# A decoder layer's prologue: x on a second queue in halves, queries' weights in four transfers, the sine later, four query products ahead of the first step

### Which function is being tuned?

```python
q = (x @ Wq).reshape(B, T, N_HEAD, HEAD_DIM).transpose(0, 2, 1, 3)
k = (x @ Wk).reshape(B, T, N_KV_HEAD, HEAD_DIM).transpose(0, 2, 1, 3)
v = (x @ Wv).reshape(B, T, N_KV_HEAD, HEAD_DIM).transpose(0, 2, 1, 3)
att = softmax(where(causal, q @ k.T * scale, -inf)); y = att @ v      # per head
x = layernorm(x + y @ Wo)
x = layernorm(x + cross_attention(x, ctx_512))
# feed-forward:
amp, ph = sigmoid(x @ amp_w + amp_b), tanh(x @ ph_w + ph_b) * pi
h = (cos(ph) + sin(ph)) * amp
for l in range(2):
    h = layer_norm(h + (h @ ent_w[l] + ent_b[l]) @ ent_pw[l] + ent_pb[l])
    mod = cos(phase[l]) + sin(phase[l])
    h = layer_norm(h + sum_p((h @ path_w[l][p] + path_b[l][p]) * mod[p]))
x = layernorm(x + h)
```

### What does the change do?

x of the first sequence is loaded by two transfers issued by ScalarE, the feature chunks 0 to 1 and 2 to 3, and is split half by half behind the keys' weights; the keys' product waits for each half by itself. The queries' weights are laid out in advance as four contiguous blocks of 256 KB, one for each group of heads, and loaded by four transfers, each with a semaphore of its own (shared with the feed-forward's, whose waits go from 16 to 32). The phases are loaded between the second and the third of them. Two pieces of the queries' weights instead of one are split ahead of the drain of sk 0. The sine stands behind the drain of sq 1 instead of sk 0. sq 3 goes from the first step into the prologue.

```diff
--- before.py
+++ after.py
@@ -263,7 +263,7 @@
         wo = {"self": "wo", "cross": "wout", None: None}[self.before]
         U, out = ("fu", None), [[], [], [], []]
         if own == "self":
-            out[0] += [("vt", 0), ("sq", 2), ("sq", 3)] if wo else [("sv", 1), ("sq", 3)]
+            out[0] += [("vt", 0), ("sq", 2), ("sq", 3)] if wo else [("sv", 1)]
             if after == "self" and wo:
                 out[1] += [("sk", 0), ("sv", 0)]
                 out[2] += [(wo, 0), ("sq", 0)]
@@ -340,7 +340,8 @@
 GATES = ("ph", "amp")
 BY_VECTOR = ("eb",)
 UNITS_OF_STEP = 3
-PROLOGUE = [("sk", 0), ("sq", 0), ("sq", 1), ("sq", 2)]
+PROLOGUE = [("sk", 0)] + [("sq", i) for i in range(NG)]
+SINE_BEHIND = ("sq", 1)
 SPLIT = ("sk", "sq", "ck", "cq", "x1t", "xt")
 STACKED = ("sk", "sq", "ck", "cq")
 P_BANKS = (3, 4)
@@ -555,7 +556,9 @@
     for n, width in (("w_k", KT * KV), ("w_q", KT * D), ("w_v", KT * KV), ("w_o", KT * D)):
         w_raw[n] = zone_raw[:, raw_at:raw_at + width]
         raw_at += width
-    s_wraw = {n: sem(f"s_raw_{n}") for n in w_raw}
+    s_wraw = {n: sem(f"s_raw_{n}") for n in w_raw if n != "w_q"}
+    s_wq = ffn.s_wraw
+    s_x0a, s_x0h, s_x0l = sem("s_x0a"), sem("s_x0h"), sem("s_x0l")
     PARKED = 2 + KT
     PARKING = [2 * 4 * D + 2 * D, 2 * 4 * D + 3 * D] + [KT * KV + n * D for n in range(KT)]
     PARKED_FREE = 2
@@ -583,9 +586,13 @@
         return tile.rearrange("p (k n) -> p k n", k=KT)[:, :, i * P:(i + 1) * P]
 
     def by_rows(n, off):
-        return [(n, [W(h, off + c, D) for h in range(2)], w_raw[n][:, c:c + D]) for c in range(0, w_raw[n].shape[1], D)]
-
-    SELF_PIECES = by_rows("w_k", OFF_K) + [("w_q", [by_columns(w_q[:, h, :], i) for h in range(2)], by_columns(w_raw["w_q"], i)) for i in range(KT)] + \
+        return [(s_wraw[n], [W(h, off + c, D) for h in range(2)], w_raw[n][:, c:c + D]) for c in range(0, w_raw[n].shape[1], D)]
+
+    def raw_query(i):
+
+        return w_raw["w_q"][:, i * D:(i + 1) * D]
+
+    SELF_PIECES = by_rows("w_k", OFF_K) + [(s_wq[i], [by_columns(w_q[:, h, :], i) for h in range(2)], raw_query(i).rearrange("p (k n) -> p k n", k=KT)) for i in range(KT)] + \
                   by_rows("w_v", OFF_V) + by_rows("w_o", OFF_WO)
     CROSS_PIECES = [("w_ckv", 0, OFF_CKV)] + [("w_cq", c, OFF_CQ + c * D) for c in range(KT)] + [("w_ckv", 1, OFF_CKV + D)] + \
                    [("w_cout", c, OFF_COUT + c * D) for c in range(KT)]
@@ -663,12 +670,17 @@
                 l, k = path_index(t)
                 q.dma_start(A["fd"][l, 1].rearrange("p k d -> k p d")[k], pair[:, 0, :]).then_inc(s_pst, 16)
 
-            q.dma_start(xT_raw, xT_of[0]).then_inc(s_xT, 16)
+            def load_query(i):
+                q.dma_start(raw_query(i), A["w_q"][i]).then_inc(s_wq[i], 16)
+
             load_weights("w_k")
-            load_weights("w_q")
+            load_query(0)
+            load_query(1)
             for l in range(NL):
                 rows = slice(l * WROWS, (l + 1) * WROWS)
                 q.dma_start(waves[rows, :].rearrange("r (w q) -> r w q", w=NP), A["phase"][l * NP * KT:(l + 1) * NP * KT, :].rearrange("(w k) (g q) -> (k g) w q", w=NP, q=WQ)).then_inc(s_phase, 16)
+            load_query(2)
+            load_query(3)
             load_weights("w_v")
             for l in range(NL):
                 q.dma_start(path_rows[l * WROWS:(l + 1) * WROWS, :].rearrange("r (w q) -> r w q", w=NP), A["path_b"][l].rearrange("w (r q) -> r w q", q=WQ)).then_inc(s_pb, 16)
@@ -720,6 +732,7 @@
             for name in PROLOGUE:
                 stack(pro, name)
                 if name[0] == "sk":
+                    wait_alone(q, s_x0l, 1, s_passed)
                     wait_alone(q, s_xs, 1, s_passed)
                     q.dma_start(xT_raw, xT_of[1]).then_inc(s_xT, 16)
 
@@ -973,8 +986,8 @@
             def weights(first, last):
                 for n in range(first, last):
                     if n < OUTPUTS:
-                        name, (to, _), src = SELF_PIECES[n]
-                        s.wait_ge(s_wraw[name], 16)
+                        s_raw, (to, _), src = SELF_PIECES[n]
+                        s.wait_ge(s_raw, 16)
                     else:
                         m = n - OUTPUTS
                         to, (src, s_home, value) = W(0, CROSS_PIECES[m][2], D), piece_home(m)
@@ -1047,18 +1060,24 @@
                 pr.drain(t_amp, ("amp", m), ffn.amplitude(s, m, pr.tile(t_amp, ("amp", m), banks)))
                 ffn.h0_hi(s, m, m + 1)
 
+            xT_of = A["xT"].rearrange("(k p) (b s) -> b p k s", p=P, b=B)
+            H = KT // 2
+            s.dma_start(xT_raw[:, 0:H, :], xT_of[0][:, 0:H, :]).then_inc(s_x0a, 16)
+            s.dma_start(xT_raw[:, H:KT, :], xT_of[0][:, H:KT, :]).then_inc(s_xT, 16)
+            weights(0, KEYS)
+            s.wait_ge(s_x0a, 16)
+            s.activation(xT[:, 0, 0, 0:H, :], xT_raw[:, 0:H, :], ACT.Copy).then_inc(s_x0h, 1)
             s.wait_ge(s_xT, 16)
-            s.activation(xT[:, 0, 0, :, :], xT_raw, ACT.Copy).then_inc(s_x0, 1)
-            weights(0, KEYS + 1)
+            s.activation(xT[:, 0, 0, H:KT, :], xT_raw[:, H:KT, :], ACT.Copy).then_inc(s_x0, 1)
+            weights(KEYS, KEYS + 2)
             for n, name in enumerate(PROLOGUE):
                 projection(pro, name)
-                weights(KEYS + 1 + n, min(KEYS + 2 + n, QUERIES))
-                if n == 0:
+                weights(min(KEYS + 2 + n, QUERIES), min(KEYS + 3 + n, QUERIES))
+                if name == SINE_BEHIND:
                     s.wait_ge(s_mod, MOD_LINKS - 1)
                     s.activation(waves, waves, ACT.Sin).then_inc(s_sin, 1)
             weights(QUERIES, VALUES)
 
-            xT_of = A["xT"].rearrange("(k p) (b s) -> b p k s", p=P, b=B)
             x1_of = A["x1"].rearrange("b (t p) d -> b p t d", p=P)
 
             def body(t):
@@ -1209,12 +1228,15 @@
                     ins = v.tensor_tensor(acc[:, m, :], pr.tile(t, name, banks)[:, :], acc[:, m, :], ALU.add)
                 pr.drain(t, name, ins)
 
-            v.wait_ge(s_x0, 1)
-            v.tensor_tensor(xT[:, 0, 1, :, :], xT_raw, xT[:, 0, 0, :, :].bitcast(F32), ALU.subtract).then_inc(s_xs, 1)
-            weights(0, KEYS + 1)
+            weights(0, KEYS)
+            H = KT // 2
+            for half, s_hi, s_lo in ((slice(0, H), s_x0h, s_x0l), (slice(H, KT), s_x0, s_xs)):
+                v.wait_ge(s_hi, 1)
+                v.tensor_tensor(xT[:, 0, 1, half, :], xT_raw[:, half, :], xT[:, 0, 0, half, :].bitcast(F32), ALU.subtract).then_inc(s_lo, 1)
+            weights(KEYS, KEYS + 2)
             for n, name in enumerate(PROLOGUE):
                 projection(pro, name)
-                weights(KEYS + 1 + n, min(KEYS + 2 + n, QUERIES))
+                weights(min(KEYS + 2 + n, QUERIES), min(KEYS + 3 + n, QUERIES))
             weights(QUERIES, VALUES)
 
             def body(t):
@@ -1364,7 +1386,15 @@
 
                 kind, i = name
                 tok, own, nxt = slice(i * P, (i + 1) * P), t.par, 1 - t.par
-                if kind == "sk":
+                if kind == "sk" and t is pro:
+                    free(t, name)
+                    out = pr.tile(t, name, banks)[:, 0:S]
+                    for kts, s_lo in (((0, 1), s_x0l), ((2, 3), s_xs)):
+                        t_.wait_ge(s_lo, 1)
+                        ins = split_products(t_, out, lambda h, c: W(h, OFF_K + c * KV, KV), lambda h, c: xT[:, nxt, h, c, :], kts,
+                                             first=kts[0] == 0, last=kts[-1] == KT - 1)
+                    pr.filled(t, name, ins)
+                elif kind == "sk":
                     t_.wait_ge(s_xs, t.lin(1, 2))
                     feature_major(t, name, lambda h, c: W(h, OFF_K + c * KV, KV), lambda h, c: xT[:, nxt, h, c, :], range(KT))
                 elif kind == "sv":
@@ -1433,7 +1463,6 @@
                     pr.filled(t, name, gate_products(t_, pr.tile(t, name, banks), gates, xT, kind, i))
 
             t_.wait_ge(s_const, 5)
-            t_.wait_ge(s_xs, 1)
             for name in PROLOGUE:
                 t_.wait_ge(s_wlo, KEYS if name[0] == "sk" else KEYS + 1 + name[1])
                 projection(pro, name)
@@ -1671,7 +1700,7 @@
 
         n, c = divmod(k, KT)
         if c == 0:
-            s.wait_ge(self.s_wraw[n], 16)
+            s.wait_ge(self.s_wraw[n], 32)
             if n % 2:
                 s.wait_ge(self.s_id, KT * (n // 2 + 1))
         s.activation(self.W[n][:, 0, c * D:(c + 1) * D], self.stage_raw[n][:, c, :], ACT.Copy).then_inc(self.s_whi, 1)
@@ -1763,7 +1792,7 @@
 
             def residual_of_path(l):
 
-                g.wait_ge(s_wraw[2 * l + 1], 16)
+                g.wait_ge(s_wraw[2 * l + 1], 32)
                 for c in range(KT):
                     own = stage_raw[2 * l + 1][:, c, c * P:(c + 1) * P]
                     g.tensor_tensor(own, own, ident[:, :], ALU.add).then_inc(s_id, 1)
@@ -2056,7 +2085,7 @@
         "ctxT": c(a["ctx_512"].reshape(B * S, L).T),
```

(2 more changed lines are left out.)

### Where does the old version spend its time?

One profiled execution on the slowest core, in us unless ns is written; L12 is line 12 of the kernel. 1 busy time (PEld: TensorE's weight loads), 2 busy tenths in 40 slices (PEclk: granted clock), 3 DMA queues, 4 the chain that ended last, 5 costly groups with the idle time before them and its releaser, 6 DMA issues.

```text
span 912.6 us, 19433 instructions
## 1 busy us (share of the span) xinstructions
PE 859.2 (94%) x5812; PEld 715.6 (78%) x5812; DVE 677.2 (74%) x2061; ACT 547.3 (60%) x1665; POOL 485.6 (53%) x792
## 2 busy tenths in 40 slices
PE   5899999999899999999999999998999999999993
PEld 4788888888787788888888887777778778877773
DVE  3788888888886977777877777758874675666556
ACT  4765556655765666665856556756745645564563
POOL 5256554664765745454645432227760781583387
PEclk9999999999999999999999999999999999999997
DMA  5764445434484946584764638634002002001001
GB/s 179 214 189 148 137 130 169 157 130 148 155 236 140 277 139 213 161 248 124 203 170 160 186 98 272 207 112 162 1 24 70 1 1 93 1 1 44 4 1 47
DMA packets 79411, 117.49 MB, mean 129 GB/s; under 512 B 8416, under 2 KB 42208, under 8 KB 78688
## 3 DMA queue, kind: packets, MB, share of 16 engines
q1 hardware_dynamic: 75888, 112.81, 39.8%
q10 hardware_dynamic: 3440, 3.67, 1.3%
HBM read 58.25 MB, written 17.31 MB: 83 GB/s over the span
## 4 chain that ended last, share of the span: by engine, by line
PE 57%; DVE 5%; SPq 3%; POOL 2%; DMA 2%; issue 2%; ACT 2%; POOLq 0%; DVEq 0%; ACTq 0%
PE bank L161 44%; PE bank L1475 4%; PE bank L2000 3%; PE bank L1461 2%; PE bank L1498 2%; SPq L692 1%; PE bank L1502 1%; DVE stats L1902 1%; DMA xres<-in_x 1%; DVE w_ffn L1687 1%; ACT prob L1081 1%; POOL hT L1795 1%; PE bank L1410 1%; DVE y L1916 1%; DMA x1b<-in_w_cout 1%
## 5 line engine op out<-in xcount | busy, mean ns | idle before, releaser
L1081 ACT ACTIVATE prob<-bank,nmax 128x128 f32<-128x128 f32 (+1 forms) x512 | 209.6, 432 | 33.4 <-DVE nmax L1226 30.6
L161 PE MATMUL bank<-w_ffn,hT 128*128 128x512 f32 x768 | 188.7, 396 | 1.0 <-DVE w_ffn L1687 0.9
L1226 DVE CUSTOM_DVE_ANT_0 bank<-bank,mask 128x128 f32<-128x128 f32 (+1 forms) x512 | 168.1, 385 | 2.8 <-DVE cv L1174 2.3
L161 PEld LDWEIGHTS bank<-w_ffn,hT 128*128 128x128 f32 x768 | 140.2, 188 | 30.0 <-issue 1.3
L904 POOL TENSOR_TENSOR zone<-raw,zone 128x256 fp32r<-128x256 f32 x128 | 96.1, 783 | 60.1 <-ACT zone L1035 60.1
L1475 PE MATMUL bank<-ident,prob 128*128 128x128 f32 x768 | 119.2, 278 | 1.7 <-ACT probT L1094 1.4
L1094 ACT ACTIVATE probT<-bank 128x512 f32<-128x512 f32 x97 | 58.5, 604 | 97.0 <-PE bank L1502 96.8
L161 PE MATMUL bank<-xT,w_q 128*128 128x256 f32 x768 | 103.2, 286 | 11.8 <-DVE o L1247 9.5
L161 PEld LDWEIGHTS bank<-xT,w_q 128*128 128x128 f32 x768 | 99.1, 193 | 17.3 <-issue 6.1
L1081 ACT ACTIVATION_READ_ACCUMULATOR prob<-bank,nmax 128x1 f32 x512 | 110.9, 217 | 0.0
L1856 ACT ACTIVATE ht<-bank,cols 128x128 f32<-128x128 f32 x192 | 72.4, 459 | 53.1 <-PE bank L2000 53.1
(11 more groups left out here) (131 smaller groups left out, 1506.7 us busy)
## 6 DMA issues: line engine op xcount, KB each, us to landing
q<-stage SPq DMA_DIRECT2D x192, 128.0 KB, 2.4
k<-kstage SPq DMA_DIRECT2D x48, 256.0 KB, 4.2
x<-xres SPq DMA_DIRECT2D x16, 512.0 KB, 4.6
raw<-in_ent_wT SPq DMA_DIRECT2D x32, 256.0 KB, 4.1
raw<-in_ent_pw SPq DMA_DIRECT2D x32, 256.0 KB, 4.6
raw<-in_path_w SPq DMA_DIRECT2D x8, 512.0 KB, 3.6
xres<-in_x SPq DMA_DIRECT2D x8, 512.0 KB, 3.9
x1b<-x SPq DMA_DIRECT2D x8, 512.0 KB, 5.1
```

Source lines behind the costliest of these rows:

```text
L161: ins = t.matmul(out, lhs(a, k), rhs(b, k), start=first and n == 0 and m == 0, stop=last and n == len(kts) - 1 and m == 2, skip_group_chec ...
L1081: ins = s.activation(prob[:, u, c * width:(c + 1) * width], banks[u][:, c * width:(c + 1) * width], ACT.Exp, scale=-1.0, bias=nmax[:, i % ...
L1226: ins = v.tensor_tensor_reduce(scored, scored, mask[:, S - width:S], scale=-1.0, scalar=3e38, op0=ALU.add, op1=ALU.min, accum_out=nmax[:, ...
```

### How long did it take before?

| | |
|---|---|
| time, median of 3 runs | 916.15 us (915.48 to 920.8) |
| span of the profiled execution | 912.6 us |
| TensorE matmul (PE) busy | 859.2 us, 94% |
| VectorE (DVE) busy | 677.2 us, 74% |
| ScalarE (ACT) busy | 547.3 us, 60% |
| GpSimd (POOL) busy | 485.6 us, 53% |
| DMA, mean | 129 GB/s |
| chain of waits: PE share | 57% |

### Faster or slower?

About level: a run takes 0.24% less time than it did.

| | before | after |
|---|---|---|
| time, median of 20 runs each | 916.23 us (913.7 to 920.8) | 914.46 us (911.75 to 916.36) |
| ratio after to before, 95% interval | | 0.9976 [0.9966, 0.9987] |
| span of the profiled execution | 912.6 us | 912.9 us |
| the after execution's own time | | 914.89 us |
| PE busy | 859.2 us | 860.8 us |

What follows compares the result with a forecast made beforehand. The prediction took the bound to be the prologue's path to the first scores, with TensorE 94% busy behind it. It summed 916.15 - 3.9 (first scores) - 0.5 (fourth product) = 911.8 us, range 909.0 to 914.8.

Steps and rivals of the forecast that it cites:

- the first scores would start at 16.4: Prologue: copies of q issued near 12.7 us bring the first scores at 16.4 instead of 20.30 us, 3.9 us less.
- the fourth query product's move: First step, bounded by ScalarE: the fourth product's 1.60 us on TensorE leaves it with its drain, counted as 0.5 us.
- the same 3.7 us from there to the first scores: Prologue: from the start of the copies of q to the first scores takes 3.7 us, as in the kernel before.
- The first product: Prologue: with x and the keys' weights on two queues, those weights split first, it starts at about 6.0 instead of 7.60 us.
- 12.7: SyncE in the prologue: after the copies of k and the next x's load, copies of q start near 12.7, not 16.61 us.
- The four transfers of the queries' weights: Prologue: their first quarter is landed and split by about 9.0 us, when sk ends, so sq0 ends at about 11.3.
- The place of the sine: ScalarE in the prologue: the sine holds it to 15.8 us ahead of sq0's drain; moved, it falls into a later wait.
- drains piled up behind the later sine: Rival: GpSimd's gate chain ends late, third and fourth drains and the exponentials' table wait; ends at 917 us; slower given 0.02.
- a shift of the start would carry nearly whole: Whole kernel behind the prologue: TensorE is kept 94% busy, so an earlier start should reach the end nearly whole.

### Why was the prediction right in its side and wrong in its size?

The prediction said 911.8 us, 4.4 us less than before: 3.9 us because the first scores would start at 16.4 instead of 20.30 us, and 0.5 us for the fourth query product, which leaves the first step. Measured were 914.46 us against 916.23, ratio 0.9976 [0.9966, 0.9987], so 1.8 to 2.2 us. The side was right. Both terms were wrong, in opposite directions: the first scores came 0.46 us sooner and not 3.9, and the fourth product's move was worth more than 0.5 us.

**The main cause of the gain is the fourth query product's move, which the prediction priced at 0.5 us.** With that product back in the first step and everything else as changed, the kernel took 917.6 us, ratio 1.0013 [0.9998, 1.0027]: all of the gain gone, a difference of 3.4 us to the changed kernel's 0.9976. (The kernel before took 917.01 us on that chip.) So without the move the earlier loads bring nothing that can be measured. With the move alone, on the kernel before, it took 915.14 us, 0.9985 [0.9965, 1.0004], which would be 1.4 us but is not clear of zero. The worth of the parts doesn't add up: putting the product back costs 3.4 us and loading the queries' weights in one transfer again 1.4 us, more together than the whole gain. The prediction reasoned that the first step is bounded by ScalarE and that 1.60 us of TensorE's time count there for little. The traces show a chain across three engines instead. In the kernel before, ScalarE drained the product only behind its exponentials (25.48 us), VectorE idled 1.87 us for that and took the second step's maxima up only then (26.28, now 24.74), and the next exponentials waited for the maxima. So from the first exponential of the first step to that of the second 5.17 us passed before and 4.06 after, although a product in between ran at half clock; it was 3.67 with the move alone, and 5.47 with the product put back. In the prologue the product costs TensorE nothing, because it waits there for the copies of q anyway. A part that the prediction had not seen is that the drain of that product also held SyncE's queue: with the product in the step the 1 MB load of w_o goes out at 27.88 us instead of 21.90. There it delays small stores and by them the 1 MB broadcast of mod, which takes 9.7 us to land instead of 6.6, and TensorE waits 3.81 us until 45.84 us for a later copy of q. With w_o loaded ahead of the first step this wait was gone from the trace, but the ratio only went from 1.0013 to 1.0003 [0.9987, 1.0018]. The two intervals overlap, so how the 3.4 us divide between that chain and the queue stays open.

**The step that failed is "the same 3.7 us from there to the first scores".** The prediction took the time from the issue of the copies of q to the first scores over from the kernel before. It was 5.75 us, which is 2.1 of the 3.4 us by which the first scores missed the 16.4 us; the other 1.4 us is the later issue of the copies, told below. The copies of q 0 took 4.1 us to land instead of 2.4, because the 512 KB load of the next x is now issued 0.5 us ahead of them and no longer 2.5 us: what was sped up is the work between the two, not the load. With that load put behind the copies of q 0, they landed in 2.3 us, the first scores started at 17.20 us instead of 19.84, and the kernel took 912.06 us, 0.995 [0.9937, 0.9963], where the kernel before took 917.01. That is about the gain that had been forecast for the change, but by luck in the sum: the first scores are 3.1 us sooner and not 3.9, and the fourth product's move gives more than 0.5 us.

**The first product did not start at 6.0 us but at 7.50 (7.60 before).** The prediction let x and the keys' weights land sooner because they are on two queues. They did not: the second half of x landed 5.4 us after its issue at 1.28, so x was whole at 6.7 us, where the kernel before splits it from 4.43. The keys' weights landed at 5.3 (5.1 before). In the first 10 us the transfers moved 211 GB/s, after 210 before. The Trainium skill, DMA: Bandwidth & Descriptors, section "Issuing engines are not separate DMA queues", states that transfers issued by several engines run on the same 16 DMA engines and interleave, so that only issue time is saved. The trace agrees, with those 211 and 210 GB/s. The late start of the first product and a first query product that took about 2.7 us, where 2.3 were counted, made the copies of q start at 14.09 us and not at 12.7.

**The four transfers of the queries' weights did what was said.** The prediction had their first quarter landed and split before the keys' product ends. Their first piece is split at 7.24 us instead of 10.21. In one transfer again, the kernel took 916.06 us, 0.9991 [0.9979, 1.0004], and its first scores came 0.83 us later.

**The place of the sine was blamed for more than it did.** It did hold ScalarE to 15.8 us before, but since its data came late. With the phases loaded earlier it can stand at its old place: 914.37 us, 0.9973 [0.9962, 0.9985], the changed kernel's ratio. The danger that the prediction named, drains piled up behind the later sine, didn't arise either: the third product's drain follows the sine at 16.55 us, and the copies of q are issued without a gap.

**A lead does carry to the end.** The prediction said that a shift of the start would carry nearly whole. The kernel with the load of x put behind the copies of q 0 was 2.64 us ahead of the changed kernel at the first scores. It lost 1.0 us of that right away, waiting 2.34 us for the copies of q 1, was 2.4 us ahead at the first store of x, and had 2.4 us in the ratio.

### What carries over to other kernels?

When a change speeds up the work between a large load and a small copy that the next stage waits for, the two collide: look at what is issued just ahead of the critical copy on the same transfer engines, and put the load behind it if its reader can wait (2.4 us here). A product made where TensorE waits for a transfer anyway is nearly free. Inside a step look beyond its matmul time, at its drain, which here held VectorE's next maxima and the transfers queued behind it. The second queue brought no data sooner here, since the transfers moved as much per second as with one.

### What did the runs show of the hardware?

- The twelve matmuls of the first product take 2.90 us and twelve of the same shape take 1.60 us later. The profile shows a granted clock of 1.00 for both stretches, so the slow start has to be read from the durations and not from the clock row. It is near the 2.67 us that such a product takes at a granted clock of 0.50; that it is the clock is inferred from that.
- The fall to a granted clock of 0.50, which is 1.2 of 2.4 GHz, came behind an idle of 2.29 us in one kernel (20.3 to 23.7 us), and didn't come behind an idle of 2.34 us in another (19.9 to 22.3 us). In the kernel before it came behind an idle of 1.80 us (31.8 to 35.2 us). The Trainium skill, TensorE: Matmul & The Clock Gate, section "What's actually happening", says that the clock is set by how busy TensorE has been recently and has two states; the traces agree on the two states (0.50 and 1.00), and show that the length of one idle alone does not tell whether it falls. What does was not tried.
- The value product behind such a fall took 2.67 us instead of 1.60 us.
- A copy of 128 KB landed in 2.3 to 2.4 us when a load of 512 KB was issued 2.5 us ahead of it or behind it, and in 4.1 to 4.5 us when that load was issued 0.5 us ahead of it.
